# A second expert layer on kept weights, and a mask product in front of a norm in linear attention

## What was changed

Layer 6 keeps its buffers (the router weights, the biases, the halved up and down weights and their sources) through stages 7 and 8. Layer 8 gets them, loads nothing and has no `early`; its waits for the weights are waits for layer 6's. In the linear attention's VectorE program the mask product of chunk c+1 (`outer(c + 1)`) stands between `add(c - 1)` and its `finish_dve`; before it stood at the head of the next turn, behind `finish_dve`.

```diff
         def pre_l2(m):
+            hi, lo = XNr[1 - m % 2], XTr[1 - m % 2]
...
+            if m == L2_SECOND:
+                return Pre(lambda q: None, l2_kept["buf"] + ((hi, lo),), route=l2_kept["wr"], halve_act=halve_act, halve_pool=halve_pool,
+                           loaded=L2_FIRST)
+            at = len(mem["used"])
             wr, wrb = take("wr", 8), take("wrb", 8)
...
+            l2_kept["wr"], l2_kept["used"] = wr, mem["used"][at:]
+            l2_kept["buf"] = (wrb, bu, (wuh, wul), (wdh, wdl))
+            return Pre(sp, l2_kept["buf"] + ((hi, lo),), route=wr, early=early, halve_act=halve_act, halve_pool=halve_pool, loaded=m)
...
-                    q.wait_ge(*w_lo.at(n, "up"))
+                    q.wait_ge(*w_lo.at(L2_FIRST, "up"))
...
-                        q.wait_ge(*w_lo.at(n, "down", f + 1))
+                        q.wait_ge(*w_lo.at(L2_FIRST, "down", f + 1))
...
                     e.tensor_tensor(xc, xc, r4(bank[place["out", c]]), ALU.add).then_inc(*xsum.tick(m, c))
-                    finish_dve(q, m, c, nxt)

                 project(0)
                 close(0)
+                outer(0)
                 for c in range(CHUNKS):
-                    outer(c)
                     if c + 1 < CHUNKS:
                         project(c + 1)
                         close(c + 1)
                     if c > 0:
                         add(c - 1)
+                    if c + 1 < CHUNKS:
+                        outer(c + 1)
+                    if c > 0:
+                        finish_dve(q, m, c - 1, nxt)
                 add(CHUNKS - 1)
+                finish_dve(q, m, CHUNKS - 1, nxt)
```

More of the change, by code:

```diff
@@ L76, with __init__ @@
 class Pre:
-    def __init__(self, sp, buf, pe=None, act=None, dve=None, pool=None, late=None, issue=None, route=None, early=None, halve_act=None, halve_pool=None):
+    def __init__(self, sp, buf, pe=None, act=None, dve=None, pool=None, late=None, issue=None, route=None, early=None, halve_act=None, halve_pool=None, loaded=None):
         nothing = lambda q: None
         none = lambda q, c: None
-        self.sp, self.buf, self.route = sp, buf, route
+        self.sp, self.buf, self.route, self.loaded = sp, buf, route, loaded
         self.early, self.halve_act, self.halve_pool = (f or none for f in (early, halve_act, halve_pool))
@@ L307, in begin_pe @@
                 stage.free(q, "logits")
-                q.wait_ge(*pre_in[m % 2].at(m))
+                q.wait_ge(*pre_in[m % 2].at(m if pre.loaded is None else pre.loaded))
             for c in range(CHUNKS):
@@ L1288, in build, with halve_act, halve_pool @@
         l2_add = signal("l2_add")
+        L2_FIRST, L2_SECOND = 6, 8
+        l2_kept = {}
         def pre_l2(m):
+            hi, lo = XNr[1 - m % 2], XTr[1 - m % 2]
+            cut = lambda z, c: z[:, c * 512:(c + 1) * 512]
+            def halve_act(q, c):
+                q.wait_ge(*xt_set.at(m, c))
+                q.e.copy(cut(hi, c), cut(XT[m % 2], c)).then_inc(*x_hi.tick(m, c))
+            def halve_pool(q, c):
+                q.wait_ge(*x_hi.at(m, c))
+                q.e.tensor_tensor(cut(lo, c), cut(XT[m % 2], c), cut(hi, c).bitcast(F32), ALU.subtract).then_inc(*x_lo.tick(m, c))
+            if m == L2_SECOND:
+                return Pre(lambda q: None, l2_kept["buf"] + ((hi, lo),), route=l2_kept["wr"], halve_act=halve_act, halve_pool=halve_pool,
+                           loaded=L2_FIRST)
+            at = len(mem["used"])
             wr, wrb = take("wr", 8), take("wrb", 8)
@@ L1296, in pre_l2 @@
             wdv = wd.rearrange("p (f e n) -> p f e n", f=3, e=8)
-            hi, lo = XNr[1 - m % 2], XTr[1 - m % 2]
-            cut = lambda z, c: z[:, c * 512:(c + 1) * 512]
             def sp(q):
@@ L1470, in dve @@
                 q.wait_ge(*logits.at(n))
-                q.wait_ge(*pre_in[n % 2].at(n))
+                q.wait_ge(*pre_in[L2_FIRST % 2].at(L2_FIRST))
                 lg = te3(lg_sb[:, :])
@@ L2773, in build @@
         for n in range(LAST):
-            mem["used"] = list(held[n]) + (l1_kept["used"] if L1_FIRST < n <= L1_SECOND else [])
+            mem["used"] = list(held[n]) + (l1_kept["used"] if L1_FIRST < n <= L1_SECOND else []) + (l2_kept["used"] if L2_FIRST < n <= L2_SECOND else [])
             s, nxt = made[n][1](n, nxt, prepare)
```

## The computation

```python
x = x + 0.5 * _L2_ffn_ref(_layernorm(x), L2_ffn_Wr, L2_ffn_br, L2_ffn_W_up, L2_ffn_b_up, L2_ffn_W_down, L2_ffn_b_down)   # 6
x = x + _L2_attn_ref(_layernorm(x), L2_attn_Wq, ..., L2_attn_bo)                                                       # 7
x = x + 0.5 * _L2_ffn_ref(_layernorm(x), L2_ffn_Wr, ..., L2_ffn_b_down)                                                # 8

def _L2_ffn_ref(x, Wr, br, W_up, b_up, W_down, b_down):      # each of 8 experts takes its best n_tok / 8 tokens
    Sm = softmax(xf @ Wr + br)
    G_t, idx_t = top_k(Sm.T, n_tok // 8)
    mid = silu(tokens @ W_up[group] + b_up[group])           # two experts share one W_up; F = 341
    out = mid @ W_down + b_down
    y = zeros_like(xf).at[idx].add(G[..., None] * out)

def _L2_attn_ref(x, Wq, bq, Wk, bk, Wv, bv, Wo, bo):         # 16 heads of 8, 4 sequences of 512
    q = elu(x @ Wq.T + bq) + 1.0
    k = elu(x @ Wk.T + bk) + 1.0
    v = x @ Wv.T + bv
    kv = einsum('bshd,bshe->bhde', k, v)
    out = einsum('bshd,bhde->bshe', q, kv)
    return out @ Wo.T + bo
```

## Where the time went without the edit

| what | value |
|---|---|
| median of the runs | 1897.41 us |
| the profiled execution's own time | 1902.18 us |
| its span | 1900.4 us |
| TensorE / VectorE / ScalarE / GpSimd busy | 82% / 65% / 54% / 34% |
| linear attention, 1109 to 1147 us (38.00 us): TensorE, VectorE, GpSimd busy | 26.78, 26.52, 28.10 us |
| granted TensorE clock there | 0.81 |
| second expert layer, 1165 to 1290 us (125.00 us): TensorE, VectorE, GpSimd busy | 116.31, 89.45, 80.55 us |
| granted TensorE clock there | 0.93 |
| DMA from 1095 to 1168 us | 2.16 MB |

### Its profile

One profiled execution on the slowest core, in us unless ns is written; L12 is line 12 of the kernel. 1 busy time (PEld: TensorE's weight loads), 2 busy tenths in 40 slices (PEclk: granted clock), 3 DMA queues, 4 the chain that ended last, 5 costly groups with the idle time before them and its releaser, 6 DMA issues.

```text
span 1900.4 us, 25690 instructions
## 1 busy us (share of the span) xinstructions
PE 1566.6 (82%) x9076; PEld 1078.6 (57%) x9076; DVE 1239.4 (65%) x2903; ACT 1028.3 (54%) x1862; POOL 646.2 (34%) x675
## 2 busy tenths in 40 slices
PE   4998399998799699859989877985695799995596
PEld 3776133333477588538869756974594222224586
DVE  5687388884688743564346865774484688865476
ACT  2554278787454355345447624752374378882264
POOL 3674200001377200223055657664434100002632
PEclk9998579999799799969989987987697699996798
DMA  4110714400221200010000010003272722300355
GB/s 149 59 55 12 141 28 51 51 1 1 75 68 38 67 1 1 1 45 1 1 11 1 1 45 1 1 1 103 65 217 60 171 45 41 51 1 23 115 170 151
DMA packets 109590, 100.71 MB, mean 53 GB/s; under 512 B 18566, under 2 KB 95350, under 8 KB 109240
## 3 DMA queue, kind: packets, MB, share of 16 engines
q1 hardware_dynamic: 104702, 92.23, 20.7%
q0 software_dynamic: 3968, 6.05, 0.9%
q10 hardware_dynamic: 792, 0.79, 0.2%
HBM read 85.26 MB, written 13.81 MB: 52 GB/s over the span
## 4 chain that ended last, share of the span: by engine, by line
PE 29%; DVE 15%; ACT 3%; issue 3%; another core or an unknown queue 3%; DMA 2%; POOL 2%; SPq 1%; POOLq 1%; DVEq 0%; ACTq 0%
PE bank L93 6%; PE bank L94 6%; PE bank L95 6%; DVE x L1511 5%; PE bank L2349 2%; PE bank L2394 2%; PE bank L2379 2%; DVE mx L2566 2%; DVE hl L1999 1%; DVE st L201 1%; POOL rs L219 1%; PE bank L184 1%; PE bank L1868 1%; DVE xn L240 1%
## 5 line engine op out<-in xcount | busy, mean ns | idle before, releaser
L2566 DVE TENSOR_REDUCE mx<-bank 128x1 f32<-128x512 f32 (+1 forms) x512 | 317.8, 679 | 69.4 <-PE bank L2349 69.3
L2496 ACT ACTIVATE e<-bank 128x512 f32<-128x512 f32 x512 | 266.9, 603 | 59.0 <-PE bank L2379 58.3
L2379 PE MATMUL bank<-qq,kk 99*128 99x512 bf16 (+1 forms) x512 | 163.1, 394 | 5.3 <-ACT e L2496 5.3
L2633 POOL TENSOR_TENSOR osb<-ot,rc 128x128 f32<-128x128 f32 x32 | 13.9, 435 | 441.1 <-DVE rc L2591 441.1
L1527 POOL TENSOR_TENSOR midl<-mid,midh 128x512 fp32r<-128x512 f32 (+1 forms) x96 | 131.8, 1381 | 72.8 <-ACT midh L1447 72.6
L2379 PEld LDWEIGHTS bank<-qq,kk 99*128 99x128 bf16 (+1 forms) x512 | 39.7, 98 | 160.9 <-ACT e L2496 134.5
L1043 DVE TENSOR_TENSOR hl<-q,hh 128x512 fp32r<-128x512 f32 x64 | 44.8, 699 | 127.8 <-ACT hh L1013 105.8
L93 PE MATMUL bank<-wdh,midh 128*128 128x256 f32 (+1 forms) x384 | 112.9, 294 | 9.9 <-DVE x L1511 9.7
L2349 PE MATMUL bank<-qq,kk 72*128 72x512 bf16 x256 | 91.6, 420 | 30.8 <-DMA qq<-scratch 22.3
L2480 ACT CAST qq<-bank 3x512 bf16<-3x512 f32 (+1 forms) x128 | 73.9, 577 | 67.8 <-PE bank L2356 63.9
L218 POOL TENSOR_SCALAR rs<-mv 128x4 f32<-128x4 f32 x48 | 11.5, 239 | 290.8 <-DVE mv L205 289.6
(11 more groups left out here) (406 smaller groups left out, 4615.4 us busy)
## 6 DMA issues: line engine op xcount, KB each, us to landing
w<-in_L_ffn_W SPq DMA_DIRECT2D x30, 512.0 KB
w<-in_L_ffn_W SPq DMA_DIRECT2D x30, 256.0 KB
qq<-scratch SPq DMA_DIRECT2D x19, 384.0 KB
w<-in_L_ffn_w_kernel SPq DMA_DIRECT2D x16, 344.0 KB
w<-in_L_ffn_w_kernel SPq DMA_DIRECT2D x16, 320.0 KB
wo<-in_L_ffn_wo_kernel SPq DMA_DIRECT2D x16, 320.0 KB
w<-in_L_ffn_W SPq DMA_DIRECT2D x30, 128.0 KB
g<-sorted_x SPq DMA_DIRECT2D x26, 128.0 KB
```

Of the source, the lines that this page charges most:

```text
L2379: e.matmul(b_bank(t, u, j), keys(kk[0:K], t, b)[:, k * 128:(k + 1) * 128], queries(qq[0:K], t, b), start=True, stop=True).then_inc(*at_b.t ...
L2496: e.activation(er[u][:, j * 512:(j + 1) * 512], b_bank(t, u, j), ACT.Exp, bias=0.0, scale=scale).then_inc(*at_e.tick(n, t, u, j))
L2566: e.tensor_reduce(mxa[t % 3][:, o:o + nkb], bank[place_a["a", t, u, j]].rearrange("p (k n) -> p k n", k=nkb), X, ALU.max).then_inc(*at_max ...
```

## Expected

In the linear attention TensorE and VectorE hand work to each other, neither full; the last exposed wait was taken as one of order. Terms -4.7 + 0.6 = -4.1 us, giving 1893.2 us, range 1890.8 to 1895.8.

## On the chip

About level: a run takes 0.23% less time than it did.

| | median | runs | lowest to highest |
|---|---|---|---|
| before | 1901.62 us | 20 | 1893.51 to 1905.92 us |
| after | 1897.07 us | 20 | 1889.34 to 1900.62 us |

The ratio is 0.9977, with a 95% interval of 0.9967 to 0.9987: about 4.4 us faster, between 2.5 and 6.3 us. The 20 runs of before include the three whose median, 1897.41 us, was known ahead. The profiled execution after took 1897.50 us, its span is 1895.7 us.

The account below looks back on a forecast made before the run.

Parts of the forecast that it names:

- TensorE's wait of 5.01 us: Linear attention, chunk 3: with the mask product ahead of the norm, TensorE starts the read matmul 4.7 us earlier.
- VectorE's norm of four operations: Linear attention, norm of chunk 0: falls from 4.24 to about 1.2 us without GpSimd's weight halving beside it.
- the two engines slow each other: Linear attention: VectorE's norm and GpSimd's halving beside it slow each other; the norm takes 4.24 us instead of 1.20.
- The read and the output projection behind it: TensorE, 2.05 + 1.72 us, covering VectorE's norm and statistics; perhaps 1 us more gain at a higher read clock.
- A wait of 0.6 us in the chunk before: Linear attention, chunk 2: the mask product behind the addition waits for TensorE, giving back 0.6 us on the chain.
- everything behind the next addition moves up unchanged: Linear attention after the read: the next addition comes as early as TensorE allows, and all behind it moves up unchanged.
- the wait one of order: Linear attention: TensorE's 5.01 us wait comes from the 0.26 us mask product standing behind VectorE's norm and statistics.
- That last halving: GpSimd's other halving of second-layer weights in the linear attention: off the chain, so dropping it buys nothing.
- The 2.1 MB of loads: Second expert layer's weight loads: off the chain, so dropping them buys nothing; the weights were ready anyway.
- The other side: Second expert layer: granted clock 0.88 instead of 0.93 costs about 6.6 us, ending about 1900 us; chance of slower 0.05.

Follow-up runs that it names:

- the repeat: Changed kernel and kept weights with the old order, run again side by side against before: ratios 0.9970 and 0.9979, stages 50.59 and 51.92 us.

## Looking back

### Why the difference came out close and the time did not

**The main cause.** The kernel became about 4.4 us faster (ratio 0.9977, 0.9967 to 0.9987) because GpSimd no longer halves the second expert layer's weights beside VectorE's norms in the linear attention. From the first matmul of that stage to the next layer's router it takes 50.74 us instead of 55.54. With the weights kept and the old order it takes 51.98 us, so 3.56 of the 4.80 us come from the kept weights by themselves, and the new order adds 1.24 once the halving is gone. With the new order alone it takes 55.94 us and the kernel the same time as before (ratio 1.0003, 0.9987 to 1.0019). With the changed kernel and only the halving put back, into spare tiles and without any load, it takes 55.50 us (ratio 0.9995, 0.9982 to 1.0008). The price sits in two norms of four operations each: behind the last outer product that kernel is 5.24 us slower than the changed one, and the two norms take 5.21 us more (3.57 and 3.86 us instead of 1.11 each).

**The time: wrong, through its starting level.** The forecast was 1893.2 us, within 1890.8 to 1895.8; measured were 1897.07. It took the median of three runs of before, 1897.41 us, as the level and set its range around that, and the three lay within 1.01 us of each other. Over 20 runs the kernel before spreads from 1893.51 to 1905.92 us with a median of 1901.62, so the three had been fast ones by 4.2 us. In two later sets of 25 and 23 runs its median was 1901.73 and 1905.20 us. This is the step that failed: the starting level was 4.2 us too low, and the range of 5 us made no room for that. The same difference from 1901.62 us would have given 1897.4. The page of before held a warning, for its profiled execution took 1902.18 us, 4.77 us above the median of the three. Why the three were fast is not known. The changed kernel spreads alike, and its mean granted TensorE clock goes with it only loosely: 0.894 in its fastest run (1889.34 us), but 0.890 both in its slowest (1900.62 us) and in one of 1895.32 us. What makes the spread is not shown.

**The difference: forecast -4.1 to -4.2 us, measured -4.4, in the stage -4.80.** The place and the slow norm were named rightly, but that the sum fits so closely is in part luck, for terms were off in opposite ways:

- TensorE's wait of 5.01 us ahead of the read matmul of the last chunk was named as the place, rightly. It fell to 0.43 us, 4.58 us less where 4.7 were forecast.
- VectorE's norm of four operations was forecast to fall from 4.24 to about 1.2 us because GpSimd's halving ran beside it. It fell to 1.11 us, and with the halving put back it took 3.57 us: right. That the two engines slow each other held one way only: the subtractions beside the norm took 2.48 us, and 2.50 us where no norm ran. And the first of the four operations (0.69 us) ran beside GpSimd's addition of a bias, not yet beside the halving. The Trainium skill, SBUF — State Buffer, section "SBUF: two separate sides", describes a pair of SBUF ports shared by the two engines as an exclusive lock held for a whole instruction; the trace agrees as far as it goes, since the four norm operations (0.69, 1.06, 1.42 and 1.30 us) each end 0.08 to 0.09 us behind the GpSimd instruction beside them. The lock itself is not seen in these traces.
- The read and the output projection behind it were counted at 2.05 + 1.72 us, perhaps 1 us less at a higher clock. From the read's start to the next addition it was 2.04 us, against 3.80 before: 1.76 us less, and none of it was in the sum. The clock did it: the two read matmuls of 512 columns took 2.05 us at a granted clock of 0.50 (1.2 GHz), after TensorE had idled for 5.01 us, and 1.10 us at 1.00 (2.4 GHz), after 0.43 us; the output projection behind them took 1.92 and 1.05 us, at the same two clocks. With the kept weights and the old order the read took 1.61 us at 0.64, after 1.88 us of idling.
- A wait of 0.6 us in the chunk before was forecast, since the mask product now stands right behind an addition. It came as 0.65 us, and up to the end of the last outer product the stage was 0.69 us longer. Among the kernels with kept weights the new order makes this part 0.59 us longer, and 0.44 us in the repeat. With the order alone changed the same wait came (0.66 us), yet this part was 0.28 us shorter than before. So the size was right where the halving is gone, but the wait is not all that moved.
- That everything behind the next addition moves up unchanged missed: the addition came 6.35 us nearer to the outer product's end (2.46 instead of 8.81 us), but the norm behind it then waited 0.87 us for GpSimd's 1/std, which in the old timing had been ready at 1145.15, 3.2 us ahead of it. From the addition to the router it took 0.86 us more. So 6.35 - 0.69 - 0.86 = 4.80 us.
- The forecast called the wait one of order and let the new order and the dropped halving share one gain, as if either could bring it. This step failed too, though the sum does not show it. The order alone opened the wait (0.43 us in that run too) and won nothing: the norm of the first chunk took 4.52 us, and the next norm rose from 1.20 to 3.86 us because it now ran beside the last halving. That last halving, counted as off the chain, was so only in the old order.
- The 2.1 MB of loads were counted as free, and no run shows a price of theirs. With the new order the stage takes 55.94 us with loads and halving and 55.50 us with the halving alone; the first norm, 4.52 against 3.57 us, is more than that difference, and it ran beside four GpSimd instructions in the one and three in the other.

**The other side**, a second expert layer at a lower granted clock, did not come: its clock is 0.93 after (1158.3 to 1283.3 us), as before.

### What to carry to other kernels

When a helper engine's preparation runs beside another engine's work, its price is what it does to the neighbour's instructions: compare the same operation with and without it in one trace before you move anything. Opening a wait by reordering moves other work into new neighbourhoods, so ask what each moved instruction will now run beside. For a change of a few microseconds, time the stage between two fixed instructions and set a forecast's level and range by the spread of many single runs, not by three that happen to agree.

### What the runs showed of the hardware

VectorE's operations do not all suffer beside GpSimd. The norm reads and writes SBUF with a single tensor input: 0.33 us at the least, 1.42 at the most. An operation on two SBUF tensors (the last step of k's elu, 128x512) took 0.69 us at its shortest, in the kernel with only the order changed, and 1.0 to 1.3 us in most places; what stood beside each was not sorted out. The addition to `x`, with one input in PSUM, took 0.67 us at 1131.11 in the kernel before with the cast of GpSimd's halving beside it (1130.58 to 1132.08), and 0.67 us at 1129.12 in the changed kernel with GpSimd idle. GpSimd's two subtractions took 2.48 to 2.51 us together whether VectorE's norm ran beside them or not. The cast ahead of them did vary, 1.03 us beside the norm and 1.50 us at 1130.58 in the kernel before, where it started during VectorE's last step of k's elu; what the 0.47 us came from was not tested. The Trainium skill, SBUF — State Buffer, section "Who interferes with whom", says that a VectorE instruction with at most one SBUF input outside the modes that use both ports does not contend with GpSimd; the addition agrees, with its 0.67 us in both cases. The norm has one tensor input too and is slowed, so by that rule it would have to run in one of those modes; no run shows the mode.

The changed kernel shows the same pattern where GpSimd halves the normed `x` for the second expert layer: the norms of the last two chunks take 2.05 us each instead of 1.11, before the change as after. In the first of them one operation of four took 1.28 us (1145.60 to 1146.88), beside a GpSimd subtraction that ran from 1145.54 to 1146.80.
